# A gated delta-rule layer with a perceptron: statistics earlier in the set-up, norms scaled on ScalarE, the perceptron's layers one step sooner

## The chip, the cores and the metric

The kernel runs on one core of a Trainium2 chip. The time is that of the device in microseconds, the median of three runs. The core has TensorE (PE in the profile; PEld are its weight loads), VectorE (DVE), ScalarE (ACT), GpSimd (POOL) and SyncE (SP), which here only issues DMAs. Each engine takes its instructions in the order written; engines wait for each other by semaphores.

## The reference

Eight sequences of 512 tokens with 256 features (32-bit floats) pass through two layers, each `x = x + norm(layer(norm(x)))`, where norm takes off the mean over the features and divides by the root of the variance.

The first layer is a gated delta rule with 16 heads. Per head, `x` is projected to q, k and v (128 wide each), each passes a causal convolution of four taps and SiLU, and q and k are scaled to unit length. A state of 128 by 128 is decayed, corrected by k and v and read by q at each token:

```
M = M * exp(g_t);  M = M + k_t (v_t - k_t M) b_t;  o_t = q_t M
```

The outputs are normed, gated with SiLU(z) and projected back to 256 features, summed over heads.

The second layer is a perceptron 256 - 512 - 512 - 256 with biases and two ReLUs.

## The kernel before

**Set-up.** For each of the eight sequences `statistics_of_x(i)` (L869) takes mean and variance on VectorE from four chunks of 128 tokens and writes `shift` and `ve`; `root_of_x(i)` on GpSimd takes the root and multiplies the shift by it; ScalarE's `normed(i)` scales the chunks (Identity with scale and bias, L637); TensorE's `turn_x(i)` transposes them into one of four PSUM banks per half; ScalarE's `high_x(i)` copies the high part (L646), VectorE's `low_x(i)` subtracts it (L885). `gate_logits(i)` multiplies both parts with the gate weights, SP writes them to a scratch in HBM. The order on VectorE is: statistics 0; then, for each i, statistics i+1 and the low part of i. ScalarE goes: scaling i+1, high part of i. TensorE goes: turning i+1, logits of i. `shift`, `ve` and `rs` have three places, the input tiles four, so that SP loads sequence i+4 after the turning of i; after the export of sequence 1 it issues seven DMAs of constants (L378, L380). After the last logits a serial chain on VectorE works out the decays (`gate_decays`), and the first projections start.

**Running steps.** 128 pairs of head and sequence (`PAIRS`; the last eight are head 15) pass a software pipeline. Step a starts pair a (projection, convolution) and carries pairs a-1 to a-4 (triangular inverse by levels, state, output) further. Each engine has one written-out list of calls per step; `take_sum(i, p)` on ScalarE and `add(i, p)` on GpSimd add a pair's share to `attn`, which holds all sequences. Calls named `fill(i, a)` put other work at fixed places in these lists.

**Drain.** Steps 128 to 131 (called steps 0 to 3 here, step a minus `PAIRS`) end the pairs that are still on their way, and the fills put in the norms and the perceptron. For sequence b there are three norms: (0, b) of the first layer's result, (1, b) of the second layer's input, after the residual add, (2, b) of the perceptron's result. Each one is `statistics` and `variance` on VectorE, `root` on GpSimd (L548) and `normalise` on VectorE (L1084). The pieces 0 to 7 of sequence b (`norm_piece`) are placed in step b, and 8 and 9, the scaling into `xn`, in step b+1. Then TensorE's `turn_input(b)` transposes `xn`, ScalarE and VectorE split it (`turned_high`, `turned_low`), and TensorE runs `first_layer(b, n)`, `second_layer(b, n)` for four tiles n each and `third_layer(b)`. After each tile ScalarE's `hidden` applies bias and ReLU (L795), copies the high part (L798), and GpSimd's `hidden_low` subtracts it (L543). Tiles alternate between two PSUM banks, `g0` and `g1`, and so do the turnings of sequences 0 and 1. The weights are split into high parts on ScalarE (`high_weights`) and low parts on GpSimd (`low_weights(n)`, L538), one n in each of steps 0 to 2.

In the drain before, the turning and first layer of sequence 0 stand in step 1, its second layer and the turning of sequence 1 in step 2, the first layer of sequence 1 in step 3.

**Tail.** The third layer of sequence 0, then for b = 1 to 7: second layer of b, turning of b+1 in the middle, first layer of b+1, third layer of b. VectorE's `result(b)` adds the bias and takes the statistics; `finish(b)` scales and adds `x`; SP stores. The norms of sequences 4 to 7 are taken here.

Of the kernel before, what the change touches and what calls it, by code (L numbers as in the profile page):

```python
# [71 lines left out]
def delta_heads(nc, ctx, sem, allocate, w_heads, w_gates, a_log, dt_bias, conv_w, norm_w, w_out, identity, masks,  # L72
# [122 lines left out]
    x1_ready, xn_ready = sem("x1_ready"), sem("xn_ready")  # L195
# [3 lines left out]
    turned_in, xlo_ready, highs = sem("turned_in"), sem("xlo_ready"), sem("highs")  # L199
# [116 lines left out]


    order = [("turn", 0, kt) for kt in range(KT)] + [("h", 0, n) for n in range(HT)] + [("turn", 1, kt) for kt in range(KT)]
    for b in range(NSEQ):
        order += [("h", 2 * b + 1, n) for n in range(HT)]  # L320
        if b < NSEQ - 1:
            order += [("h", 2 * b + 2, n) for n in range(HT)]
    place = {use: k for k, use in enumerate(order)}
    norms_in_order = [(i, b) for b in range(4) for i in range(2)]
    for b in range(NSEQ):
        norms_in_order += [(2, b)] + [(i, b + 4) for i in range(2) if b + 4 < NSEQ]

    def turned_tile(b, kt):

        return sums_of(place["turn", b, kt]) if b < 2 else (flat(tr), bk[:, :])[kt]  # L330

    def norm_number(i, b):

        return norms_in_order.index((i, b))

    with nc.Block() as block:
        @block.sync
        def _(sp):
# [77 lines left out]
            sp.dma_start(w_raw[:, :, :].rearrange("p k n -> p (k n)").rearrange("p (k n) -> p k n", k=HT), w3).then_inc(w_in, DMA)  # L416
            sp.wait_ge(w_split, 4 * HEADS + 8)
            sp.dma_start(raw2[:, :, :], w2[:, KT:HT, :]).then_inc(second_in, DMA)
# [10 lines left out]
        def _(pool):  # L429
# [101 lines left out]
            def low_weights(n):  # L531

                raw = raw2 if n < 2 else w_raw
# [12 lines left out]
            def root(i, b):  # L546
                pool.wait_ge(var_done, norm_number(i, b) + 1)
                nc.gpsimd.tensor_tensor(rs[:, i, :], ve[:, i, :], halves[:, 1, :], ALU.pow).then_inc(root_done, 1)  # L548

            def fill(i, a):  # L550

                b = a - PAIRS
                if b >= 0:
                    if i == 0 and b:
                        hidden_low(b - 1, 0)
                        hidden_low(b - 1, 1)
                    elif i == 1:
                        root(0, b)
                    elif i == 2:
                        root(1, b)  # L560
                        if b:
                            hidden_low(b - 1, 2)
                    elif i == 3:
                        if b:
                            hidden_low(b - 1, 3)
                        if b < 3:
                            low_weights(b)
# [49 lines left out]
            for b in range(NSEQ):  # L617
                if b + 1 < NSEQ:
                    hidden_low(2 * b + 3, 0)
                root(2, b)  # L620
                if b + 1 < NSEQ:
                    for n in range(1, HT):
                        hidden_low(2 * b + 3, n)
                if b + 4 < NSEQ:
                    root(0, b + 4)
                if b + 2 < NSEQ:
                    for n in range(HT):
                        hidden_low(2 * b + 4, n)
                if b + 4 < NSEQ:
                    root(1, b + 4)  # L630

        @block.scalar
        def _(act):
# [127 lines left out]
            def high_weights(n):  # L761


                act.wait_ge(*((second_in, DMA * (n + 1)) if n < 2 else (w_in, DMA * (HEADS + 2))))
                for done in proj:
                    wait(act, done, min(PAIRS - 1 + n, PAIRS))
                for kt in range(KT):
                    hi, raw = (w2_of[n][:, 0, kt, :], raw2) if n < 2 else (w_hi[1][:, kt, :], w_raw)
                    nc.scalar.activation(hi, raw[:, kt, :], ACT.Copy).then_inc(highs, 1)

            def turned_high(b):
                for kt in range(KT):
                    if b < 2:
                        act.wait_ge(tile_done, place["turn", b, kt] + 1)
                    else:
                        act.wait_ge(turned_in, KT * (b - 2) + kt + 1)
# [5 lines left out]
            def hidden(layer, n):  # L782
                j, k = HT * layer + n, place["h", layer, n]
# [15 lines left out]

            def fill(i, a):  # L800
                if a == PAIRS + 1:
                    hidden(0, i - 1) if i else turned_high(0)
                if a == PAIRS + 2:
                    hidden(1, i - 1) if i else turned_high(1)

            def fill_last(i, a):
                if a == PAIRS + 3:
                    hidden(2, i)
                elif i == 0 and PAIRS <= a:
                    high_weights(a - PAIRS)  # L810

            for a in range(PAIRS + LAST_STAGE):
# [10 lines left out]
                fill_last(0, a)  # L823
# [4 lines left out]
                fill(1, a)  # L828
                fill_last(1, a)
                take(1, a - 1)  # L830
                convolve(K, a)
                fill(2, a)
                fill_last(2, a)
# [7 lines left out]
                fill(3, a)  # L841
                fill_last(3, a)
# [5 lines left out]
                fill(4, a)  # L848
            for b in range(1, NSEQ):
                for n in range(HT):  # L850
                    if n == HT - 2 and b + 1 < NSEQ:
                        turned_high(b + 1)
                    hidden(2 * b + 1, n)
# [776 lines left out]
```

## Time and profile before

| | |
|---|---|
| median of three runs | 2740.84 us (2740.29 to 2745.92) |
| profiled execution | 2742.43 us, its span 2740.6 us |
| TensorE busy | 2639.9 us, 96% of the span |
| VectorE | 2298.7 us, 84% |
| ScalarE | 2199.1 us, 80% |
| GpSimd | 2013.3 us, 73% |
| mean granted TensorE clock | 0.986 of 2.4 GHz |

Busy time is the sum of an engine's instructions. The shares are means over stages that differ much, so they have to be read by stage. A granted clock of 1.00 means 2.4 GHz throughout; 0.5 means 1.2 GHz. The median of the runs is 1.6 us below the profiled execution.

### The profile page before, as it was taken

What the parts mean: (1) busy time and instruction counts of PE and PEld (TensorE: products, weight loads), DVE (VectorE), ACT (ScalarE), POOL (GpSimd) and SP (SyncE); (2) the same over time, 40 slices, a digit from 0 to 9 for tenths busy, and PEclk for the clock granted to TensorE, in tenths of its full rate; (3) what the DMA queues carried; (4) which work ended last, traced back from release to release, by engine and by line L of the source; (5) the groups of instructions that cost most, each with busy time, mean ns of one, the idle gap of its engine ahead of it and who ended that gap; (6) DMA issues with size and microseconds to landing.
All of it is one profiled execution on the core that took longest, in us unless ns stands there. A gap on an engine that the chain in (4) does not pass through costs nothing.

```text
span 2740.6 us, 71042 instructions
## 1 busy us (share of the span) xinstructions
PE 2639.9 (96%) x23972; PEld 2315.8 (84%) x23972; DVE 2298.7 (84%) x4976; ACT 2199.1 (80%) x7380; POOL 2013.3 (73%) x1799
## 2 busy tenths in 40 slices
PE   5599999999999999999999999999999999997898
PEld 4488888888888888888888888888888888886687
DVE  4788888888888888888888888888888888887684
ACT  4588888888888888888888888888888888885343
POOL 3378778778777778777778777778777778775554
PEclk9899999999999999999999999999999999998999
DMA  5222222222222222222222222222222223220010
GB/s 205 90 79 101 88 86 94 97 76 103 86 80 101 88 86 95 93 79 103 85 89 94 83 90 96 87 87 101 79 95 94 82 92 103 98 75 30 16 47 32
DMA packets 77957, 238.82 MB, mean 87 GB/s; under 512 B 8480, under 2 KB 23712, under 8 KB 61472
## 3 DMA queue, kind: packets, MB, share of 16 engines
q1 hardware_dynamic: 77600, 234.26, 24.3%
q8 instruction: 199, 3.26, 0.5%
q14 instruction: 158, 1.29, 0.2%
HBM read 221.12 MB, written 13.11 MB: 85 GB/s over the span
## 4 chain that ended last, share of the span: by engine, by line
PE 90%; DVE 4%; POOL 2%; issue 2%; ACT 1%; DMA 0%; POOLq 0%; DVEq 0%; SPq 0%
PE pj L1284 26%; PE pj L1437 9%; PE tr L1291 9%; PE g L1331 8%; PE st L1393 5%; PE op L1413 4%; PE op L1414 4%; PE st L1423 4%; PE st L1400 3%; PE g L1465 3%; PE bk L1352 2%; PE bk L1363 2%; PE bk L1366 2%; PE bk L1383 1%; PE g L1352 1%
## 5 line engine op out<-in xcount | busy, mean ns | idle before, releaser
L935 DVE SCALAR_TENSOR_TENSOR conv<-pj,cw,conv 128x511 f32<-128x511 f32 (+2 forms) x1152 | 847.1, 745 | 50.3 <-ACT conv L675 36.4
L1284 PE MATMUL pj<-xt,w_hi 128*128 128x512 f32 x2048 | 683.6, 415 | 0.0
L493 POOL TENSOR_TENSOR kq<-kq,cum 128x512 f32<-128x512 f32 x256 | 441.6, 1745 | 0.0
L1284 PE MATMUL pj<-xt,w_lo 128*128 128x512 f32 x1024 | 403.9, 394 | 0.0
L522 POOL TENSOR_TENSOR inv<-inv,x 128x512 f32<-128x512 f32 x128 | 148.2, 1158 | 337.4 <-ACT inv L734 337.4
L1284 PEld LDWEIGHTS pj<-xt,w_hi 128*128 128x128 f32 x2048 | 347.9, 190 | 45.5
L675 ACT ACTIVATE conv<-pj,cw 128x512 f32<-128x512 f32 x384 | 265.9, 693 | 120.9 <-PE pj L1284 110.4
L1012 DVE TENSOR_TENSOR y<-bk,mask 128x256 f16<-128x256 f32 x512 | 216.3, 423 | 163.8 <-PE bk L1352 157.5
L529 POOL TENSOR_TENSOR attn<-attn,part 128x512 f32<-128x512 f32 x256 | 326.6, 1276 | 0.0
L694 ACT ACTIVATE squares_out<-tr 128x128 bf16<-128x128 f32 x1024 | 273.0, 300 | 46.7 <-PE tr L1291 46.7
L1437 PE MATMUL pj<-wo,yt 128*128 128x256 f32 x1024 | 285.5, 402 | 0.8 <-DVE yt L1065 0.8
L726 ACT ACTIVATE x<-bk 128x256 f16<-128x256 f32 x512 | 196.0, 383 | 112.2 <-PE bk L1366 101.1
L460 POOL TENSOR_TENSOR b<-b,f 128x512 f32<-128x512 f32 x128 | 146.9, 1148 | 159.8 <-DVE f L974 159.8
L1331 PE MATMUL g<-kq 128*128 128x256 f32 x1024 | 243.2, 381 | 0.0
L694 ACT ACTIVATION_READ_ACCUMULATOR squares_out<-tr 128x1 f32 x1024 | 235.6, 232 | 0.0
L1284 PEld LDWEIGHTS pj<-xt,w_lo 128*128 128x128 f32 x1024 | 192.9, 188 | 44.8
L669 ACT ACTIVATE u<-st,f 128x128 f32<-128x128 f32 x512 | 195.5, 382 | 43.0 <-PE st L1393 21.7
L757 ACT ACTIVATE part<-pj,oc 128x256 f32<-128x256 f32 x512 | 214.9, 476 | 11.1 <-POOL oc L516 2.1
L1393 PE MATMUL st<-r,inv 128*128 128x128 f32 x1024 | 215.6, 292 | 3.4 <-DVE r L1047 1.7
L1393 PEld LDWEIGHTS st<-r,inv 128*128 128x128 f32 x1024 | 164.3, 190 | 55.9 <-DVE r L1047 23.1
L1331 PEld LDWEIGHTS g<-kq 128*128 128x128 f32 x1024 | 185.7, 191 | 19.9
L1414 PE MATMUL op<-u,qk 128*128 128x128 f32 x1024 | 199.3, 277 | 0.0
(261 smaller groups left out, 7906.4 us busy)
## 6 DMA issues: line engine op xcount, KB each, us to landing
xt<-xt_scratch SPq DMA_DIRECT2D x126, 1024.0 KB, 4.8
decay<-decay_scratch SPq DMA_DIRECT2D x128, 256.0 KB, 5.2
cum<-cumdecay_scratch SPq DMA_DIRECT2D x128, 256.0 KB, 5.5
w_raw<-in_w_heads SPq DMA_DIRECT2D x16, 512.0 KB, 6.9
xt_scratch<-xt SPq DMA_DIRECT2D x8, 512.0 KB, 3.7
x_in<-in_x SPq DMA_DIRECT2D x8, 512.0 KB, 4.1
out<-kq SPq DMA_DIRECT2D x16, 256.0 KB, 2.2
kq<-in_x SPq DMA_DIRECT2D x6, 512.0 KB, 5.1
```

The costliest lines, as they stand in the source:

```text
L493: last = nc.gpsimd.tensor_tensor(part, part, of(cum, p)[:, :], ALU.mult)
L529: nc.gpsimd.tensor_tensor(rows, rows, part[:, 2 * i:2 * i + 2, :], ALU.add).then_inc(added[i], 1)
L675: nc.scalar.activation(conv[:, i, :], pj[:, i % 2, :], ACT.Copy, scale=cw[:, i, p // NSEQ, TAPS - 1:TAPS]).then_inc(pre[i], 1)
L694: last = nc.scalar.activation(squares_out[:, row, c, :], tr[:, c, :], ACT.Square, accum_out=of(sums, p)[:, row, c:c + 1])
L935: nc.vector.scalar_tensor_tensor(out=conv[:, i, j:SEQ], in0=pj[:, i % 2, 0:SEQ - j], scalar=cw[:, i, p // NSEQ, TAPS - 1 - j:TAPS - j], in ...
L1012: nc.vector.tensor_tensor(y[level][:, :, :].rearrange("p c (g two w) -> p c g two w", two=2, w=w)[:, :, :, 0, :], ps[:, 0:CH * HALF].rearr ...
L1284: last = nc.tensor.matmul(pj[:, i % 2, :], w[:, kt, cols], x_[:, kt, :], start=(n == 0), stop=(n == 3 * KT - 1))
L1291: last = nc.tensor.transpose(tr[:, c, :], src(c), ident[:, :])
L1331: last = nc.tensor.matmul((g0, g1)[c // 2][:, cols], of(kq, p)[:, 0, chunk(c)], of(kq, p)[:, :, chunk(c)], start=True, stop=True)
L1393: nc.tensor.matmul(st[:, 1, :], of(inv, p)[:, c, :], r[:, c, :], start=True, stop=True).then_inc(w_done, 1)
L1414: mm = nc.tensor.matmul(op[:, c, :], of(qk, p)[:, c, :], u[:, c, :], start=(c == 0), stop=True)
L1437: last = nc.tensor.matmul(pj[:, i, DM * (c % 2):DM * (c % 2) + DM], yt[:, chunk(c)], of(wo, p // NSEQ)[:, :], start=True, stop=True)
```

## The change

- **Set-up.** VectorE takes the statistics of sequences 0 and 1 first, then, for each i, the statistics of i+2 and the low part of i.
- **Scaling.** VectorE's `normalise` is gone. `variance` writes the negative mean to `shift` as well, `root` on GpSimd multiplies it by the root in a second operation, and ScalarE's new `normed(i, b)` scales the four chunks (Identity with scale and bias).
- **Placement of the norms.** (0, 0), (0, 1), (0, 2) have their statistics in steps -3, -1 and 0, and their scaling in steps -2, 0 and 1. (1, 0), (1, 1), (1, 2) have the residual add and statistics in steps -2, 0 and 1, and the scaling in steps -1, 1 and 2. The norms of sequences 3 to 7 are taken in the tail, in iteration b for sequence b+2.
- **Banks.** The turnings of sequences 0 and 1 go to the two halves of `pj` and no longer take places among the tiles' banks; the output projection of pairs 125 and 126 waits for their low parts.
- **Weights.** The second half of `w2` is loaded into `w_raw` and `w3` into `raw2` (it was the other way round). The weight splits 0 and 1 both stand in step 0; split 2 has its high part in step 1 and its low part in step 2.

The fills of the drain steps after the change (position in the list of the step in brackets, in the order of the step):

| step | TensorE | ScalarE, besides the norms | GpSimd, besides the roots |
|---|---|---|---|
| 0 | turning 0 (2), first layer 0 tile 0 (4) | weights 0 (1), 1 (2), turned_high 0 (3), hidden tile 0 (5) | low weights 0 (0), 1 (1), low part of tile 0 (3) |
| 1 | tiles 1 to 3 (0 to 2), turning 1 (3), second layer 0 tile 0 (4) | hidden tiles 1 (0), 2 (2), 3 and weights 2 (3), turned_high 1 (4), second layer's tile 0 (5) | low parts of 1 (0), 2 (1), 3 (2), second layer's 0 (3) |
| 2 | second layer tiles 1 to 3 (0 to 2), first layer of sequence 1, tiles 0 (3), 1 (4) | their hidden tiles (0, 2 to 5) | low parts 1 (0), 2 (1), 3 (2), sequence 1's 0, 1 and low weights 2 (3) |
| 3 | its tiles 2 (0), 3 (1), turning 2 (2), third layer of sequence 0 in two halves (3, 4) | hidden tiles 2 (0), 3 (2), turned_high 2 (5) | low parts 2 (0), 3 (1) |

ScalarE's `normed(0, .)` stands at position 0 of a step, after the copy of v and ahead of the output's squares, and `normed(1, .)` at position 1, after the gates. GpSimd's root of (0, .) stands at position 2 and that of (1, .) at position 0.

```diff
+    norms_in_order = [(0, 0), (1, 0), (0, 1), (0, 2), (1, 1), (1, 2), (2, 0)]
+    for b in range(1, NSEQ):
+        norms_in_order += [(i, b + 2) for i in range(2) if b + 2 < NSEQ] + [(2, b)]
...
+        return pj[:, kt, :] if b < 2 else (flat(tr), bk[:, :])[kt]
...
             def root(i, b):
                 pool.wait_ge(var_done, norm_number(i, b) + 1)
+                if b:
+                    pool.wait_ge(norm_done, norm_number(i, b - 1) + 1)
                 nc.gpsimd.tensor_tensor(rs[:, i, :], ve[:, i, :], halves[:, 1, :], ALU.pow).then_inc(root_done, 1)
+                pool.wait_ge(root_done, 2 * norm_number(i, b) + 1)
+                nc.gpsimd.tensor_tensor(shift[:, i, :], shift[:, i, :], rs[:, i, :], ALU.mult).then_inc(root_done, 1)
...
+            root(2, 0)
+            for b in range(1, NSEQ):
+                hidden_low(2 * b + 1, 0)
+                if b + 2 < NSEQ:
+                    root(0, b + 2)
+                for n in range(1, HT):
+                    hidden_low(2 * b + 1, n)
                 if b + 1 < NSEQ:
-                    hidden_low(2 * b + 3, 0)
+                    for n in range(HT):
+                        hidden_low(2 * b + 2, n)
+                if b + 2 < NSEQ:
+                    root(1, b + 2)
                 root(2, b)
...
+            def normed(i, b, chunks_=range(CH)):
+
+                act.wait_ge(root_done, 2 * norm_number(i, b) + 2)
+                if i == 1 and b:
+                    act.wait_ge(turned_in, KT * b)
+                for c in chunks_:
+                    src = norm_rows(i, b, c)
+                    last = nc.scalar.activation(xn[:, c, :] if i == 1 else src, src, ACT.Identity,
+                                                bias=shift[:, i, c:c + 1], scale=rs[:, i, c:c + 1])
+                last.then_inc(norm_done, 1)
...
+                hidden(2 * b + 1, 0)
+                hidden(2 * b + 1, 1)
+                normed(2, b - 1)
+                if b >= 2 and b + 1 < NSEQ:
+                    turned_high(b + 1)
+                hidden(2 * b + 1, 2)
+                if b + 2 < NSEQ:
+                    normed(0, b + 2)
+                hidden(2 * b + 1, 3)
                 if b + 1 < NSEQ:
                     for n in range(HT):
                         hidden(2 * b + 2, n)
+                if b + 2 < NSEQ:
+                    normed(1, b + 2)
+            normed(2, NSEQ - 1)
 
...
             statistics_of_x(0)
+            statistics_of_x(1)
             for i in range(NSEQ):
-                if i + 1 < NSEQ:
-                    statistics_of_x(i + 1)
+                if i + 2 < NSEQ:
+                    statistics_of_x(i + 2)
                 low_x(i)
...
+                    dve.wait_ge(norm_done, norm_number(i, b - 1) + 1)
+                nc.vector.tensor_scalar(shift[:, i, :], mv[:, i, :, 0], -1.0, None, ALU.mult)
                 nc.vector.tensor_scalar(ve[:, i, :], mv[:, i, :, 1], LN_EPS, None, ALU.add).then_inc(var_done, 1)
 
-            def normalise(i, b, chunks_, src, dst):
-                dve.wait_ge(root_done, norm_number(i, b) + 1)
-                for c in chunks_:
-                    last = nc.vector.tensor_scalar(dst(c), src(c), mv[:, i, c, 0:1], rs[:, i, c:c + 1],
-                                                   ALU.subtract, ALU.mult)
-                return last
...
             def finish(b):
+                dve.wait_ge(norm_done, norm_number(2, b) + 1)
                 for i in range(2):
-                    then(normalise(2, b, (2 * i, 2 * i + 1), lambda c: yo_half(i)[:, c % 2, :], lambda c: yo_half(i)[:, c % 2, :]))
                     nc.vector.tensor_tensor(yo_half(i), yo_half(i), attn[:, CH * b + 2 * i:CH * b + 2 * i + 2, :],
                                             ALU.add).then_inc(out_ready, 1)
...
+                if i < 2 and step in (-3, -1, 0):
+                    norm_piece(i, (-3, -1, 0).index(step))
+                if i >= 2 and step in (-2, 0, 1):
+                    norm_piece(i, (-2, 0, 1).index(step))
...
+            turned_low(2)
+            result(0)
+            for b in range(1, NSEQ):
+                if b + 2 < NSEQ:
+                    norm_piece(0, b + 2)
+                    norm_piece(1, b + 2)
+                finish(b - 1)
+                if b >= 2 and b + 1 < NSEQ:
+                    turned_low(b + 1)
+                if b + 2 < NSEQ:
+                    for n in range(2, 6):
+                        norm_piece(n, b + 2)
                 result(b)
-                finish(b)
-                if b + 2 < NSEQ:
-                    turned_low(b + 2)
-                if b + 3 < NSEQ:
-                    for n in (8, 9):
-                        norm_piece(n, b + 3)
-                if b + 4 < NSEQ:
-                    for n in range(8):
-                        norm_piece(n, b + 4)
+            finish(NSEQ - 1)
...
+                    if PAIRS - 3 <= p < PAIRS - 1:
+                        pe.wait_ge(xlo_ready, KT * (p - PAIRS + 3) + i + 1)
...
+                pe.wait_ge(norm_done, norm_number(1, b) + 1)
                 for kt in range(KT):
                     if b < 2:
-                        bank_free(place["turn", b, kt])
-                    elif b > 2:
-                        pe.wait_ge(xlo_ready, KT * (b - 3) + kt + 1)
+                        pe.wait_ge(part_taken[kt], PAIRS - 3 + b)
+                    elif b == 2:
+                        pe.wait_ge(*((yt_ready, PAIRS) if kt == 0 else (inv_raw, PAIRS)))
+                    else:
```

## Rows read from the trace of the kernel before

**Rows 1.** Engine busy by stage: stretch and length, busy us per engine, clock, DMA.
```profile
0.00:63.70 63.70, 38.24 (x161) 30.60 (x162) 26.49 (x98) 25.60 (x50) 24.83 (x41) 0.92 0.62 212
...
2449.20:2467.90 18.70, 18.70 (x180) 16.53 (x179) 16.34 (x36) 16.12 (x57) 15.11 (x15) 1.00 0.10 29
2467.90:2487.30 19.40, 13.21 (x146) 11.22 (x145) 16.77 (x49) 11.96 (x37) 13.87 (x13) 0.95 0.01 3
2487.30:2516.30 29.00, 21.81 (x139) 18.45 (x140) 19.10 (x44) 13.79 (x36) 13.59 (x12) 0.74 0.17 55
2516.30:2547.30 31.00, 23.40 (x107) 19.32 (x106) 19.14 (x40) 11.97 (x30) 15.25 (x14) 0.83 0.00 1
2547.30:2569.50 22.20, 14.19 (x88) 11.88 (x86) 13.99 (x40) 9.22 (x23) 14.87 (x13) 0.95 0.00 1
2569.50:2731.70 162.20, 158.45 (x864) 136.07 (x864) 105.16 (x239) 74.34 (x116) 83.28 (x67) 0.98 0.12 36
```

**Rows 2.** Chain of waits in the set-up: start, us, engine, tile, line.
```profile
36.86 1.32 DVE mstats L873 x4
...
38.95 1.02 POOL rs L587
...
40.27 2.07 ACT kq L637 x4
...
51.41 1.33 DVE mstats L873 x4
...
63.67 0.76 DVE k_tok L894
```

**Rows 3.** Engine busy over one turning and its logits, at two clocks.
```profile
42.39:49.00 6.61, 6.60 (x20) 5.26 (x20) 3.22 (x12) 2.37 (x5) 1.21 (x2) 0.56 0.40 160
49.67:53.56 3.89, 3.88 (x20) 3.00 (x20) 3.22 (x12) 0.91 (x2) 0.06 (x1) 1.00 0.34 138
```

**Rows 4.** SP's issues in the set-up, in order of time.
```profile
23.18 0.78 SPq L378 DMA_DIRECT2D cw<-in_conv_w  x1
...
27.67 0.43 SPq L355 DMA_DIRECT2D kq<-in_x  x1
```

**Rows 5.** DMA issues near 30.5 us: size and us to landing (sequence 7).
```profile
part<-in_x SPq DMA_DIRECT2D x1, 512.0 KB, 5.9
```

**Rows 6.** A running step in order of time: a mask and its reader.
```profile
2442.41 0.41 DVE L1012 TENSOR_TENSOR y<-g,mask 128x256 f16<-128x256 f32 x1
...
2442.92 0.28 PE L1363 MATMUL g<-y,x 128*128 128x64 f16 x4
```

**Rows 7.** VectorE groups by line, 2467.9 to 2740: busy us, mean ns, idle.
```profile
L1084 DVE TENSOR_SCALAR attn<-attn,mmv,rs 128x256 f32<-128x256 f32 x32 | 31.5, 1026 | 17.7 <-POOL rs L548 17.4
...
L1070 DVE BATCH_NORM_STATS2 mstats<-attn 128x6 f32<-128x256 f32 x64 | 24.0, 416 | 0.6
...
L1105 DVE TENSOR_TENSOR attn<-attn,x_in 128x512 f32<-128x512 f32 x16 | 10.6, 688 | 0.3
...
L1075 DVE BATCH_NORM_AGGREGATE mmv<-mstats 128x2 f32<-128x6 f32 x96 | 9.1, 157 | 0.8
```

**Rows 8.** Chain of waits in the drain.
```profile
2502.69 0.70 ACT e L795
...
2504.12 1.27 POOL cum_h L543
...
2528.32 2.76 PE g L1465 x12
...
2569.50 5.15 PE g L1465 x12
```

**Rows 9.** Drain in order of time: a weight split, TensorE's longest wait.
```profile
2489.52 2.59 POOL L538 TENSOR_TENSOR xt<-raw,xt 128x512 fp32r<-128x512 f32 x2
...
2569.50 0.77 PE L1465 MATMUL g<-h_hi,xt 128*128 128x512 f32 x1 [6.77 <-POOL last_h L543]
```

**Rows 10.** ScalarE groups by line: a table load.
```profile
L687 ACT ACT_TABLE_LOAD x1 | 1.3, 1283 | 0.0
```

More of the change, by code:

```diff
@@ L315, in yo_half, with tile_number, turned_tile, norm_rows @@
         return kq[2 + i][:, :, :].rearrange("p i t -> p (i t)")[:, 0:2 * DM].rearrange("p (c d) -> p c d", c=2)
[L318 to L330, printed above, removed]
+    def tile_number(layer, n):
+        return HT * layer + n
+    norms_in_order = [(0, 0), (1, 0), (0, 1), (0, 2), (1, 1), (1, 2), (2, 0)]
+    for b in range(1, NSEQ):
+        norms_in_order += [(i, b + 2) for i in range(2) if b + 2 < NSEQ] + [(2, b)]
     def norm_number(i, b):
         return norms_in_order.index((i, b))
+    def turned_tile(b, kt):
+        return pj[:, kt, :] if b < 2 else (flat(tr), bk[:, :])[kt]
+    def norm_rows(i, b, c):
+        return yo_half(c // 2)[:, c % 2, :] if i == 2 else attn[:, CH * b + c, :]
     with nc.Block() as block:
@@ new lines, in fill @@
+            def fill(i, a):
+                step = a - PAIRS
+                if i == 0 and step in (-2, 0, 1):
+                    normed(0, (-2, 0, 1).index(step))
+                if i == 1 and step in (-1, 1, 2):
+                    normed(1, (-1, 1, 2).index(step))
+                if step == 0:
+                    if i == 1:
+                        high_weights(0)
+                    elif i == 2:
+                        high_weights(1)
+                    elif i == 3:
+                        turned_high(0)
+                    elif i == 5:
+                        hidden(0, 0)
+                elif step == 1:
+                    if i == 0:
+                        hidden(0, 1)
+                    elif i == 2:
+                        hidden(0, 2)
+                    elif i == 3:
+                        hidden(0, 3)
+                        high_weights(2)
+                    elif i == 4:
+                        turned_high(1)
+                    elif i == 5:
+                        hidden(1, 0)
+                elif step == 2:
+                    if i == 0:
+                        hidden(1, 1)
+                    elif i == 2:
+                        hidden(1, 2)
+                    elif i == 3:
+                        hidden(1, 3)
+                    elif i == 4:
+                        hidden(2, 0)
+                    elif i == 5:
+                        hidden(2, 1)
+                elif step == 3:
+                    if i == 0:
+                        hidden(2, 2)
+                    elif i == 2:
+                        hidden(2, 3)
+                    elif i == 5:
+                        turned_high(2)
@@ L847, in _ @@
                 state_input(0, a - 2)
-                fill(4, a)
+                fill(5, a)
             for b in range(1, NSEQ):
[L850 to L853, printed above, removed]
+                hidden(2 * b + 1, 0)
[7 more added lines that the diff above has]
+                hidden(2 * b + 1, 3)
                 if b + 1 < NSEQ:
@@ L1096, in norm_piece @@
                         dve.wait_ge(done, PAIRS - NSEQ + b + 1)
-                    statistics(0, two, row)
+                    statistics(0, two, lambda c: norm_rows(0, b, c))
                     if n == 1:
@@ L1100, in norm_piece @@
                 elif n < 4:
-                    then(normalise(0, b, two, row, row))
-                elif n < 6:
+                    dve.wait_ge(norm_done, norm_number(0, b) + 1)
                     dve.wait_ge(of(x_loaded, b), DMA * (b // 2 + 1))
@@ L1170, in _ @@
                 gated(a - 4)
-                fill_low(a)
                 out_sums(a - 4)
@@ L1510, in fill @@
             def fill(i, a):
-                if a == PAIRS + 1:
-                    first_layer(0, i - 1) if i else turn_input(0)
-                if a == PAIRS + 2:
-                    second_layer(0, i - 1) if i else turn_input(1)
-                if a == PAIRS + 3 and i < HT:
-                    first_layer(1, i)
+                step = a - PAIRS
+                if step == 0:
+                    if i == 2:
+                        turn_input(0)
+                    elif i == 4:
+                        first_layer(0, 0)
+                elif step == 1:
+                    if i < 3:
+                        first_layer(0, i + 1)
+                    elif i == 3:
+                        turn_input(1)
+                    else:
+                        second_layer(0, 0)
+                elif step == 2:
+                    if i < 3:
+                        second_layer(0, i + 1)
+                    else:
+                        first_layer(1, i - 3)
+                elif step == 3:
+                    if i < 2:
+                        first_layer(1, i + 2)
+                    elif i == 2:
+                        turn_input(2)
+                    else:
+                        third_layer(0, (i - 3,))
             for a in range(PAIRS + LAST_STAGE):
```

173 lines of the change are left out of this document (66 added, 107 removed).

## The prediction

> **What bounds the kernel now.** I read the stages first (busy time of each engine in chosen stretches), then the chain of waits in the set-up and in the drain, then the engines in order of time around it. [rows 1] cut the span into parts with different limits. Up to 63.7 us (set-up: norm, turning and splitting of the eight sequences) no engine is busy for much over half of the time: 38.2 us of TensorE, about 26 us each of VectorE, ScalarE and GpSimd. A running step takes 18.70 us and TensorE is busy for all of them, with VectorE at 16.3, ScalarE at 16.1 and GpSimd at 15.1. In the four drain steps (2467.9 to 2569.5 us, 101.6 us together) TensorE is busy for 13.2 of 19.4, 21.8 of 29.0, 23.4 of 31.0 and 14.2 of 22.2 us, partly at a lower clock; nothing is saturated, so order and latency decide. From 2569.5 to 2731.7 us TensorE is busy 158 of 162 us: there its work decides, and the time at which this stretch begins sets the end.
>
> **Set-up: statistics two sequences ahead.** The chain [rows 2] goes round once per sequence: statistics on VectorE at 36.86, root on GpSimd at 38.95, scaling on ScalarE at 40.27 (2.07 us), turning on TensorE and the two splits, then the next statistics. From 36.86 to 51.41 it goes round twice, so 7.28 us each; every engine waits for the others. The loop closes through the order of two queues: VectorE takes statistics i+2 right after the low part of i, ScalarE scales i+2 ahead of the high part of i+1, and the low part of i+1 waits for that. One sequence more of lead opens it: what ScalarE scales ahead of the high part then had its statistics a whole low part earlier. The wait on the three-deep buffers (scaling of i-1 done) isn't binding. What is left is the slowest engine. ScalarE: 2.07 us of scaling and 0.9 of copies. VectorE: 3.2 us in a period [rows 3]. TensorE: 3.89 us for one turning and the twelve logit products at the full clock, 6.61 us where the granted clock was 0.56 (mostly the 1.2 GHz level) [rows 3]. In a period of 4 us TensorE would nearly always be at work, so I take the full clock.
>
> Then the loads are next in line. SP issues those of sequences 6 and 7 behind seven small constants, 4.5 us of issue time (23.18 to 27.67, [rows 4]); they wait for the low part of sequence 1, which now follows that of sequence 0 by VectorE's 3.2 us instead of 7.28, so the first leaves at about 19 instead of 23.18. So load 6 leaves at about 23.4 and load 7, behind the next export, at about 25. Load 7 took 5.9 us [rows 5], and lands at about 31. In-order VectorE will stall on it. Before, the time from the last statistics to the first step of the gate chain was 63.67 - 51.41 = 12.3 us [rows 2]; after it is 31 + 12.3 = 43.5, plus about 2 because sequences 5 and 6 still queue on ScalarE and TensorE in front of 7. That gives 45.5 to 46, and a gain of 17.5 us. Bounds: at the slow TensorE clock (6.6 of 7.28 us per period, six periods) 4 us; with all at 3.9 us, 20. Behind it the serial gate chain on VectorE, the first products and the first steps move forward as a block.
>
> **Norms in the last running steps.** These steps have no slack on TensorE, and the others come just in time: a mask on VectorE begins at 2442.41 and lasts 0.41, and the product that reads it starts at 2442.92 [rows 6]. What is inserted ahead of such a pair is thus mostly seen by TensorE. Per norm VectorE gets four statistics (0.416), four aggregations (0.157) and two small writes: 2.4 us; the two residual adds are 0.69 each [rows 7]. Step -3: 2.4. Step -2: 2.4 + 1.4 = 3.8, and 2.07 on ScalarE. Step -1: 2.4, and 2.07 on ScalarE. Sum 8.6 + 4.1 = 12.7 us. Lower bound 0 (VectorE idles 2.4 us in each step [rows 1], so all of it could find a gap), upper bound 12.7. I take 9, near the upper end, since [rows 6] shows no gap where the pieces stand; only ScalarE's share, put where TensorE has other products ready, I count at two thirds or less. GpSimd's three pairs of root and shift (1.3 us each from 38.95 to 40.27, [rows 2]) fit its 3.6 idle us per step [rows 1] and I count them as nothing; uncovered they would be 3.9 us.
>
> **The drain.** Removed: VectorE's scaling, 1026 ns an operation on the attention rows [rows 7], and the wait for GpSimd's root in front of each; VectorE's queue no longer stands still while the step's own chain (state, residual, correction) is behind it. Moved: layer tiles and turnings one step sooner. Added: ScalarE's scaling and the second pair of weight splits in step 0. A hidden tile costs ScalarE and the hop to GpSimd 1.43 us and GpSimd 1.27 us; a second-layer tile 2.76 us on TensorE at the full clock [rows 8]; a weight split 2.59 us on GpSimd [rows 9].
> Step 0: ScalarE gets the scaling of sequence 1 ahead of the squares and of b's high part, some 1.5 us on TensorE; GpSimd gets two weight splits (5.2 us) ahead of the inverse, but that had waited for VectorE's norm anyway. I make it 19.4 + 2.2 = 21.6 us.
> Step 1: ScalarE's work is 13.8 [rows 1] + two scalings 4.1 + one more tile 1.35 = 19.3 us in one queue, with some 2.5 us in it waiting for the root that GpSimd takes only after the output norm. The last 3.8 us of the queue lie behind the residual, so that comes at about 18; then residual, add, correction and its copy (about 3.5 us with hops), the inverse on GpSimd (1.2), the fourth low part behind it (1.27), and the second-layer tile (2.76) that stands in TensorE's queue in front of the last solve: 28 us, against 29.0.
> Step 2: TensorE has three second-layer tiles (8.3), two first-layer ones of half the size (2.8) and some 7 us of the step's own (23.4 of before [rows 1] less four tiles, a turning and what the lower clock added); the tiles lie between the links of the state chain and cover them: 18 us of work, 19.3 with the gaps, against 31.0.
> Step 3 with the third layer of sequence 0 (first part of the old tail): 12.8 us against 22.2, since the wait of 6.77 us for GpSimd's last low part [rows 9] is gone: roots of sequence 3 no longer stand in front of it, and its hidden tile is done one step sooner.
> Sum 81.7 against 101.6: 19.8 us sooner. Bounds: at the floor of the longest queue in each step (19.4 + 22 + 17 + 11) 32 us; if only the 6.77 us go and the eight microseconds of scaling in steps 0 to 2 show in full, -1.5 us. I take the middle, as it was worked out queue by queue. The swapped targets of the two weight loads are free: both leave as soon as the last split is done and land before ScalarE asks for them.
>
> **The tail.** The turning of sequence 2 is already done (-0.9) and the first tile, 5.15 us at the lower clock after the wait, becomes 2.76 [rows 8] (-2.4). In each of the sequences 1 to 5 ScalarE now has the scaling of sequence b+2 ahead of the fourth hidden tile; that tile frees its bank about 0.8 us late for the second first-layer tile: +4 (bounds 0 to 7). At the end ScalarE scales four pieces (2.07) after root and shift (1.3 instead of 1.0), where VectorE scaled in pairs between its adds: +1.0 (bounds 0.3, the longer root alone, and 2.4, with the scaling in full). Together +1.7 us.
>
> **Sum.** -17.5 + 9 - 19.8 + 1.7 = -26.6 us. The profiled execution took 2742.43 us (span 2740.6), so 2715.8 for one like it; it is 1.6 us above the median of the runs, 2740.84, and on that scale the forecast is 2714 us.
>
> **Rivals.**
> *The drain's gain is eaten* (14%): the running steps pay 12.7 and steps 1 and 2 give only 6 to 8. For it: ScalarE's queue of 19.3 us in step 1. Against it: before, most of steps 1 and 2 was waiting. Only set-up is left: 2723.
> *The set-up stays near its old period* (7%), by the slow clock or late loads: gain 5 instead of 17.5, 2727. Against it: TensorE no longer rests for half of each period, and the loads took 6 us with the DMA engines under the same exports.
> *Nothing opens in the set-up* (3%): another edge closes the same loop; 2732. I find none.
> *More is hidden* (8%): the running steps absorb the norms, the drain comes to its floor: 2740.8 - 17.5 - 25 = 2698.
> *Slower* (5%): in steps -2 to 2 six scalings stand in ScalarE's in-order queue, each waiting for a root from GpSimd's. If each holds the copies that TensorE waits for as long as the hold of 6.77 us [rows 9] plus its own 2.07, that is 53 us instead of the 12 counted: 2755. It decides from about 6.4 us a scaling on. Against it: most roots are taken a step earlier than their scaling.
> *Table loads* (3%): The load ahead of the first step's SiLU took 1.28 us and is the only one from there to the end [rows 10]; ScalarE scaled before it only. If the scaling function weren't in the table of the steps, each of the six scalings there would bring two loads, 15 us, and those between the tail's tiles about 12 more: 2742, no change. The Trainium skill (ScalarE: Activation LUTs, "Table sets: the hidden batching unit") says that cheap functions, identity among them, are in every set; by that rule there is no load and the sum stays. No row here shows this function under the second table. By the price that the page gives (2.66 us a switch, drain included) the rival would be about 2770, an estimate.
>
> **Numbers.** Forecast 60%, 2714 us. Less than 0.2% (5.5 us) is about what a measurement of this kernel can't tell from no change. Faster: 60 + 14 + 7 + 3 + 8 = 92%; same 3%; slower 5%. The range runs from the better case, 2698, to the set-up that opens nothing, 2732.
>
> **What would show it.** Set-up: the statistics of sequence 7 at about 31 us instead of 51.4, VectorE waiting for a DMA there, the gate chain's start at 45 to 46. Running: the three steps before the drain at 20 to 23 us instead of 18.7, with TensorE waiting for VectorE's masks and convolutions. Drain: steps of about 21.6, 28, 19 and 13 us, step 1 ending on GpSimd's low part. Tail: second layer of sequence 1 starting without a wait, about 23.7 us per sequence. Wrong, if TensorE's wait in the drain grows behind ScalarE's scaling, if a period in the set-up stays over 6 us, or if a table load stands among the steps.

## The result and the profile after

| | before | forecast | after |
|---|---|---|---|
| median of five runs | 2740.83 us | 2714 us (2698 to 2732) | 2729.9 us |
| ratio to before, 95% interval | | | 0.9958 [0.9947, 0.9969] |
| span of the profiled execution | 2740.6 us | | 2730.0 us |

The change gains 10.9 us, not 26.6. The sign was right, but over half of the gain is missing. That the time lies in the range is luck: the end at 2732 stood for a set-up that opens nothing, and the set-up did open; what is missing was lost elsewhere. The steps are cut where TensorE takes their first solve (step 3: its output product), up to 0.4 us beside the cuts of [rows 1]. The spans split up so:

| stretch | before | after | difference | forecast |
|---|---|---|---|---|
| start to step -3 | 2411.64 | 2396.98 | -14.7 | -17.5 |
| steps -3, -2, -1 | 18.69, 18.87, 18.69 | 21.07, 21.07, 31.05 | +16.9 | +9 |
| steps 0, 1, 2, 3 | 19.7, 28.7, 30.7, 22.5 | 24.1, 30.3, 21.5, 13.1 | -12.6 | -19.8 |
| tail | 171.1 | 170.85 | -0.25 | +1.7 |

First the stages of the changed kernel, as in [rows 1]: stretch and length, busy us (and instructions) of TensorE, its weight loads, VectorE, ScalarE and GpSimd, then the granted clock, share of the DMA engines and GB/s.

```profile
0.00:47.20 47.20, 32.95 (x161) 26.77 (x162) 26.42 (x98) 25.65 (x50) 24.87 (x41) 1.00 0.83 286
...
2418.05:2439.12 21.07, 19.37 (x180) 16.69 (x178) 18.62 (x39) 18.29 (x61) 15.46 (x15) 1.00 0.25 89
2439.12:2470.17 31.05, 21.91 (x180) 18.37 (x179) 19.67 (x55) 18.16 (x60) 16.07 (x17) 0.84 0.05 18
2470.17:2494.28 24.11, 17.38 (x160) 14.48 (x158) 19.73 (x49) 15.46 (x45) 21.63 (x21) 0.87 0.19 67
2494.28:2524.53 30.25, 22.06 (x145) 18.16 (x144) 10.29 (x30) 18.21 (x46) 11.83 (x12) 0.84 0.00 1
2524.53:2546.01 21.48, 18.57 (x95) 15.55 (x94) 2.94 (x8) 12.56 (x31) 10.68 (x10) 0.98 0.01 2
2546.01:2559.15 13.14, 12.21 (x85) 10.85 (x84) 4.31 (x7) 7.92 (x21) 9.99 (x9) 1.00 0.00 1
```

Step -1 stands out: 31.05 us in which no engine is busy for more than 22, at a granted clock of 0.84. In step 0 GpSimd is busy for 21.6 of 24.1 us. The set-up now keeps the DMA engines busy for 83% (62% in [rows 1]).

The set-up in order of time, VectorE's statistics of sequences 6 and 7 and the gate chain's start, then SP's issues of the two loads (against [rows 2, 4, 5]); in brackets the idle time before an instruction and what ended it:

```profile
30.77 1.40 DVE L933 BATCH_NORM_STATS2 mstats<-kq 128x6 f32<-128x256 f32 x4 [4.61 <-DMA kq<-in_x]
...
34.88 1.41 DVE L933 BATCH_NORM_STATS2 mstats<-part 128x6 f32<-128x256 f32 x4 [0.83 <-DMA part<-in_x]
...
47.18 0.75 DVE L954 TENSOR_SCALAR k_tok<-op,dtb 128x512 f32<-128x512 f32 x1 [3.67 <-PE op L1289]
```

```profile
24.92 0.43 SPq L356 DMA_DIRECT2D kq<-in_x  x1
...
26.42 1.12 SPq L356 DMA_DIRECT2D part<-in_x  x1
```

VectorE stalls on the loads, as forecast, and the gate chain starts 16.5 us sooner (63.67 to 47.18).

Step -1 in order of time:

```profile
2440.30 0.16 DVE L1142 TENSOR_SCALAR ve<-mmv 128x4 f32<-128x4 f32 x1
...
2442.47 1.23 POOL L461 TENSOR_TENSOR b<-b,f 128x512 f32<-128x512 f32 x1 [2.76 <-DVE f L1035]
...
2446.22 0.60 ACT L726 ACTIVATE gate<-pj 128x512 f32<-128x512 f32 x1
...
2447.89 3.40 POOL L494 TENSOR_TENSOR kq<-kq,cum 128x512 f32<-128x512 f32 x2
...
2451.25 1.01 POOL L551 TENSOR_TENSOR rs<-ve,halves 128x4 f32<-128x4 f32 x1
...
2452.33 0.20 POOL L553 TENSOR_TENSOR shift<-shift,rs 128x4 f32<-128x4 f32 x1
...
2452.57 2.07 ACT L816 ACTIVATE xn<-attn,shift,rs 128x256 f32<-128x256 f32 x4 [5.74 <-POOL shift L553]
2454.55 0.81 ACT L769 ACTIVATE part<-pj,oc 128x256 f32<-128x256 f32 x2
...
2455.46 1.19 PE L1331 MATMUL pj<-xt,w_hi 128*128 128x512 f32 x2 [7.01 <-issue]
```

VectorE has the variance of (1, 0) at 2440.46. GpSimd takes its root at 2451.25, 10.8 us later, because the root stands in its list behind the scaling of q and k. GpSimd was idle until 2442.47, but it waited there for the input of another call, which stands ahead of the root. ScalarE's scaling (`normed`, L816) waits 5.74 us for it; behind the scaling stands the copy of the output projection's sum (`take_sum`, L769), and TensorE's projection of q needs the bank that this copy frees: it starts after 7.01 idle us, at the lower clock (1.19 us for two products; 0.71 us for the same two 13 us earlier).

### The profile page after: what moved, and what is told of

Read it like the earlier page. It is cut to its first block, busy times and chain, and to the rows that moved or that the text cites. A ratio compares the mean times of both kernels' runs of the same rounds, so it can differ in the third digit from the quotient of the medians.

```text
span 2730.0 us, 71108 instructions
## 1 busy us (share of the span) xinstructions
PE 2636.8 (97%) x23972; PEld 2308.8 (85%) x23972; DVE 2244.3 (82%) x4904; ACT 2248.2 (82%) x7476; POOL 2019.0 (74%) x1823
## 4 chain that ended last, share of the span: by engine, by line
PE 90%; DVE 4%; issue 2%; ACT 2%; POOL 1%; DMA 0%; DVEq 0%; SPq 0%; ACTq 0%; POOLq 0%
PE pj L1331 26%; PE pj L1486 9%; PE tr L1338 9%; PE g L1378 8%; PE st L1440 5%; PE op L1460 4%; PE op L1461 4%; PE st L1470 4%; PE st L1447 3%; PE g L1513 2%; PE bk L1399 2%; PE bk L1410 2%; PE bk L1413 2%; PE pj L1513 1%; PE bk L1430 1%
## 5 line engine op out<-in xcount | busy, mean ns | idle before, releaser
L769 ACT ACTIVATE part<-pj,oc 128x256 f32<-128x256 f32 x512 | 215.4, 477 | 9.9 <-issue 2.1
L1378 PEld LDWEIGHTS g<-kq 128*128 128x128 f32 x1024 | 185.0, 191 | 19.8
```

Of the source, the lines that this page charges most:

```text
L1378: last = nc.tensor.matmul((g0, g1)[c // 2][:, cols], of(kq, p)[:, 0, chunk(c)], of(kq, p)[:, :, chunk(c)], start=True, stop=True)
```

## The experiments

Each is compared with runs of the kernel before on the same chip; the ratio to before is what counts across them (that of the changed kernel is 0.9958; 0.001 is 2.7 us). An interval is about 0.0013 either way, 3.6 us, so between two experiments a difference of less than some 5 us isn't clear from the ratios alone. The steps' lengths in the profiles repeat much better: step -3 took 21.04 to 21.08 us in all twelve kernels that share its code.

**The root, or the scaling's place.** e1 moves GpSimd's call, e2 ScalarE's. In the cuts of code here and below, some lines taken out at the old places are left out.

```diff
 # e1, GpSimd: root(1, 0) at the end of step -2
-                    if step in (-1, 1, 2):
-                        root(1, (-1, 1, 2).index(step))
+                    if step in (1, 2):
+                        root(1, (1, 2).index(step) + 1)
...
                 elif i == 3:
+                    if step == -2:
+                        root(1, 0)
...
 # e2, ScalarE: normed(1, 0) in step -1 at fill 2 instead of fill 1, behind both take_sum
+                if i == 2 and step == -1:
+                    normed(1, 0)
```

> Changed kernel, but GpSimd takes the root and shift of (1, 0) at the end of step -2 (behind the second add) and not in step -1 behind the scaling of q and k. Theory A (the root's place in GpSimd's queue holds ScalarE's scaling by 5.74 us, and TensorE's projection stands behind it): ScalarE's wait for the shift goes, step -1 comes from 31 to about 22 us, the time to about 2720 (2729.9 less 9 to 10). Rival B (step -1 is long by the added work of VectorE and ScalarE itself): under 3 us gained, 2727 or more. Rival C (step -1 gets shorter, but the drain gives the gain back, as its order was set by that delay): step -1 at 22 us and the four drain steps longer by 6 or more, 2727 to 2730.

> Changed kernel, but ScalarE's scaling of (1, 0) stands two places later in step -1, behind the copies of the output projection's sum and the first convolution tap of q; GpSimd's root stays where it is. Theory A (what costs is ScalarE's queue standing still ahead of the copies that TensorE waits for, wherever the root is taken): nearly the same gain as with the early root, step -1 at 22 to 23 us, 2720 to 2723. Rival B (added work): no gain, 2729 to 2731, since the same work stays in the step. Rival D (GpSimd's 1.3 us of root and shift ahead of the low part of b is what delays the step): also no gain.

Measured: e1 0.9921 [0.9907, 0.9934], e2 0.9932 [0.9919, 0.9944]; so some 10 and 7 us faster than the changed kernel. Step -1 of e1, its window and then ScalarE's scaling:

```profile
2438.08:2461.41 23.33, 19.61 (x180) 16.57 (x178) 19.68 (x55) 17.96 (x60) 16.18 (x17) 1.00 0.07 24
```

```profile
2445.66 2.07 ACT L818 ACTIVATE xn<-attn,shift,rs 128x256 f32<-128x256 f32 x4
```

The same of e2, with TensorE's longest wait:

```profile
2439.40:2464.49 25.09, 20.86 (x179) 18.22 (x178) 19.91 (x55) 18.05 (x60) 16.09 (x17) 0.93 0.07 23
```

```profile
2452.92 2.08 ACT L816 ACTIVATE xn<-attn,shift,rs 128x256 f32<-128x256 f32 x4 [1.99 <-POOL shift L553]
...
2455.59 0.29 PE L1401 MATMUL g<-t,b_hi 128*128 128x64 f16 x4 [3.09 <-ACT t L739]
```

Theory A holds. With the root early the wait is gone, the clock stays at 1.00 and the step takes 23.33 us; B falls, and so does C, as the drain's steps keep their lengths (24.12, 30.30, 21.41, 13.14). With the root left late and the scaling later, ScalarE still waits 1.99 us, and now the copies of a mask's product stand behind it, so step -1 takes 25.09, not the 22 to 23 expected. D falls too: the root stayed where it was, and the step still came down by 6 us. The wait costs by what is queued behind it.

**The two halves of the change.**

> Kernel before, with only the set-up's statistics two sequences ahead. By the inverse's start on GpSimd the changed kernel is 15.6 us ahead at the first pair and 14.7 at pair 122: theory (the lead is kept to the end, since the running steps and the drain don't depend on it): 2740.8 - 14.7 = 2726. Rival (part of the lead is lost before the drain by loads that come no sooner): 2730 or more. So the rest of the change would together cost 4 us.

> Changed kernel with the set-up of before (statistics one sequence ahead). Theory (the two parts are independent): 2729.9 + 14.7 = 2744.6, so slower than the kernel before by about 4 us: the three last running steps cost 17 us and the drain gives back 12.6. Rival (the parts depend on each other, the later start of the changed kernel's steps shifts transfers against them): 2740 or less, or 2748 or more.

e3 (in the kernel before, only the order of `statistics_of_x` and `low_x` as in the change): 0.9940 [0.9927, 0.9954], 16.4 us faster than before. e4 (the changed kernel with the old order of these calls): 1.0014 [1.0005, 1.0023], 3.8 us slower than before. The parts are independent within what the runs can tell. Norms, scalings and layers together cost time as they were placed: the interval of e4 lies above 1. By the ratios the set-up alone beats the whole change by 5 us, though the two intervals overlap.

**Roots one step sooner everywhere, and three other places in the drain.** All rest on e1.

```diff
 # e5, GpSimd, fill 3, ahead of the low part of the step
-                    if step == -2:
-                        root(1, 0)
+                    if step in (-2, 0, 1):
+                        root(1, (-2, 0, 1).index(step))
 # e6, GpSimd, step 1: fill 1 instead of fill 2
+                    if step == 1:
+                        hidden_low(0, 3)
 # e7, VectorE, step 0: after the residual
+                    if n == 4 and b == 1:
+                        variance(0, 2)
 # e8, ScalarE, step 1: fill 1 instead of fill 0
+                if i == 1 and step == 1:
+                    normed(0, 2)
+                    hidden(0, 1)
```

> e1 (ratio 0.9921), and the roots of (1, 1) and (1, 2) also taken one step sooner, behind the second add and not behind the output norm of steps 1 and 2. In the changed kernel ScalarE waits 0.60 us (step 1) and 2.33 us (step 2) for these shifts. Theory A (the same mechanism as in step -1, only smaller): both waits go, step 2 comes from 21.5 to about 19.5 us, the whole 2 to 3 us sooner, ratio 0.9911 to 0.9913. Rival (TensorE's second-layer tiles set steps 1 and 2, ScalarE has time there): within 0.5 us of e1, ratio 0.992.

e5: 0.9921 [0.9908, 0.9935], as e1. Both waits are gone in its trace, and steps 1 and 2 keep their lengths (30.5 and 21.2). So these two waits cost nothing, as the rival forecast. Its reason, that TensorE's tiles set both steps, isn't shown: step 1 ends on a low part of GpSimd's, as e6 shows next.

> e1, and in step 1 GpSimd takes the low part of the fourth hidden tile ahead of the add and the inverse, not behind them (its input is there at 2511.2, GpSimd idles 4.5 us in front of the inverse). In the changed kernel TensorE waits 2.29 us for it and then runs the second-layer tile in 5.46 us instead of 2.76. Theory (the wait, and the lower granted clock that comes with it): 2.3 us if the tile still runs at the lower clock, up to 5 us if it doesn't; ratio 0.9903 to 0.9913. Rival (the tile starts sooner, but TensorE's next links wait for ScalarE's and VectorE's chain at the end of step 1 anyway): under 1 us, 0.992.

e6: 0.9910 [0.9896, 0.9924], 3 us better than e1; its four runs (2719.5 to 2721.0 us) lie below all of e5, e7 and e8 on the same chip (2721.4 and more). Step 1 takes 25.50 us instead of 30.30. The end of step 1 in the changed kernel, in order of time, and two rows of its chain of waits (start, us, engine, tile, line):

```profile
2516.75 1.15 POOL L523 TENSOR_TENSOR inv<-inv,x 128x512 f32<-128x512 f32 x1 [4.50 <-ACT inv L746]
2517.87 1.26 POOL L544 TENSOR_TENSOR last_h<-conv,v_tok_h 128x512 fp32r<-128x512 f32 x1
...
2519.28 0.76 PE L1513 MATMUL g<-h_hi,xt 128*128 128x512 f32 x1 [2.29 <-POOL last_h L544]
```

```profile
2519.28 5.46 PE g L1513 x12
...
2526.11 2.74 PE g L1513 x12
```

In e6 the same place in order of time, and the step's window:

```profile
2503.00 1.27 POOL L544 TENSOR_TENSOR last_h<-conv,v_tok_h 128x512 fp32r<-128x512 f32 x1 [0.43 <-ACT v_tok_h L811]
...
2508.46 0.47 PE L1517 MATMUL g<-h_hi,xt 128*128 128x512 f32 x1
```

```profile
2485.81:2511.31 25.50, 19.83 (x146) 16.69 (x145) 9.45 (x29) 18.18 (x46) 11.93 (x12) 0.91 0.00 1
```

Without the wait of 2.29 us the tile starts right behind the solve and isn't at the lower clock any more: it is done 2.85 us later, at the end of the step. 4.8 us of step 1 hung on where one low part stood.

> e1, and in step 0 VectorE takes the variance of (0, 2) only behind the residual and the low parts, so not while GpSimd splits the weights. In the changed kernel its two writes of 128x4 take 1.13 and 1.30 us there (0.17 and 0.16 in step -1), and TensorE waits 1.91 us for the state's update behind them. Theory (a small VectorE operation with its operands in SBUF that meets a GpSimd operation ends with it; the state chain waits for that): the update 2.2 us sooner, of which about 1 shows, since GpSimd's own queue is full until 2489.6; step 0 at about 23, ratio 0.9917. Rival (GpSimd's queue alone sets step 0): no gain, 0.992. In both the two writes are at 0.2 to 1.3 us wherever they meet another GpSimd operation.

e7: 0.9921 [0.9907, 0.9934], no gain in the runs; step 0 takes 23.36 instead of 24.12 us, 0.76 of the 1 expected. Step 0 of the changed kernel in order of time, then VectorE in e7:

```profile
2484.41 2.49 POOL L539 TENSOR_TENSOR xt<-w_raw,xt 128x512 fp32r<-128x512 f32 x2
...
2484.57 1.13 DVE L1141 TENSOR_SCALAR shift<-mmv 128x4 f32<-128x4 f32 x1
2485.62 1.30 DVE L1142 TENSOR_SCALAR ve<-mmv 128x4 f32<-128x4 f32 x1
2486.84 0.34 DVE L1092 SCALAR_TENSOR_TENSOR m<-m,cum,st 128x128 f32<-128x128 f32 x1
...
2487.23 0.49 PE L1447 MATMUL st<-m,kq 128*128 128x128 f32 x2 [1.91 <-DVE m L1092]
```

```profile
2482.74 0.25 DVE L1143 TENSOR_SCALAR shift<-mmv 128x4 f32<-128x4 f32 x1
2482.90 0.16 DVE L1144 TENSOR_SCALAR ve<-mmv 128x4 f32<-128x4 f32 x1
```

The mechanism is there, but small in the whole.

> e1, and in step 1 ScalarE's scaling of (0, 2) and the second hidden tile stand behind the output's squares, copy of b and the state input, not ahead of them. In the changed kernel TensorE waits 3.14 us in step 1 until these squares free the output's bank, and GpSimd 3.15 us for the output norm. Theory (3.3 us of ScalarE's added work stand in front of what the step's own chain needs): TensorE's wait goes, step 1 from 30.3 to 27 or 28 us, ratio 0.9908 to 0.9913. Rival (what is put later comes late for the first-layer tiles and the gates, as ScalarE's queue of 19 us is the step's floor): within 0.7 us of e1.

e8: 0.9922 [0.9908, 0.9935]. Step 1 takes 29.09, 1.2 us less. TensorE's wait for the output's bank (3.14 us in the changed kernel, 2.06 in e1) is gone, but the one for the copy of a mask's product grows from 1.25 us in e1 to 3.12. The runs show no gain; the rival is nearer.

**What was left: the weights in step 0, the set-up's loads, the tail.** All rest on e6.

```diff
 # f1, GpSimd, step 0: fill 3 instead of fill 1
+                    if step == 0:
+                        low_weights(1)
 # f3, SP, the seven constants
-                if i == 1:
+                if i == 3:
 # f4, ScalarE, tail
                 hidden(2 * b + 1, 2)
+                hidden(2 * b + 1, 3)
                 if b + 2 < NSEQ:
                     normed(0, b + 2)
-                hidden(2 * b + 1, 3)
```

> e6 (ratio 0.9910), and in step 0 GpSimd takes the weight split 1 behind the inverse and the second add, not between the low part of b and the first add. In the changed kernel GpSimd is busy 21.6 of the 24.1 us of step 0 and idles 2.3 us right after it. Theory (GpSimd's two weight splits, 5 us ahead of the inverse, are what makes step 0 longer than its forecast of 21.6): step 0 from 24.1 to 21.6 to 22.2 us, step 1 as before, ratio 0.9902 to 0.9905. Rival (VectorE's state and residual set the inverse, GpSimd's queue only follows): step 0 under 0.5 us shorter, 0.991.

f1: step 0 takes 21.81 us, as the theory said, with GpSimd busy for 18.6:

```profile
2462.67:2484.48 21.81, 16.51 (x160) 13.84 (x159) 17.44 (x48) 15.44 (x45) 18.62 (x19) 0.95 0.24 74
```

The ratio, 0.9911 [0.9897, 0.9924], doesn't show these 2.3 us: in the profiles the last steps of f1 start 1.0 us later than those of e6 and its tail takes 0.5 us longer, and the rest lies within the interval.

> e6, and in the set-up SP issues the seven constants behind the export of sequence 3, not of sequence 1, so behind the loads of 6 and 7. In the changed kernel they take 5.7 us of issue time (19.18 to 24.88), load 7 leaves at 26.42 and VectorE waits 4.61 and 0.83 us for loads 6 and 7. Theory (these loads bound the set-up after the change): load 7 leaves at about 21 and lands at about 29, the statistics of 7 start at 29 to 30 instead of 34.9, the gate chain at 42 to 43 instead of 47.2; 4 to 5 us sooner, ratio 0.9892 to 0.9896. Rival (the transfers themselves are shared among the DMA engines, so the loads land no sooner, or TensorE's logits queue behind): under 1.5 us, 0.9905 or more.

f3: 0.9905 [0.9889, 0.9920], 1.4 us better than e6, within the uncertainty. Load 7 leaves at 24.63, only 1.7 us sooner; its statistics start at 31.67 instead of 34.88, and the gate chain at

```profile
44.86 0.75 DVE L958 TENSOR_SCALAR k_tok<-op,dtb 128x512 f32<-128x512 f32 x1 [3.95 <-PE op L1293]
```

against 48.38 in e6 and 47.18 in the changed kernel; of that 2.3 us are left at step -3. So the constants' place is worth some 2 us in the trace, half of the 4 to 5 expected, and by the runs the rival (under 1.5 us) isn't excluded; what bounds the set-up then was not tried.

> e6, and in the tail ScalarE's scaling of sequence b+2 stands behind the fourth hidden tile and not ahead of it. The forecast counted 0.8 us per sequence for that place (4 us in all); in the changed kernel a sequence takes 23.55 us instead of some 23.1, and TensorE waits 0.39 us for ScalarE's tile ahead of the second first-layer tile. Theory (that place costs about 0.5 us in each of five iterations): 2 to 2.5 us sooner, ratio 0.9901 to 0.9903, a sequence at about 23.0. Rival (the scaling then holds the first-layer tiles instead, or the turning of the next sequence): the same time within 0.7 us.

f4: 0.9931 [0.9919, 0.9944], 5.7 us slower than e6. A sequence takes 24.35 us instead of 23.55. TensorE's wait among the first-layer tiles, ahead of the second one in the changed kernel and of the third one in f4:

```profile
2595.53 0.50 PE L1513 MATMUL g<-x_hi,w_hi 128*128 128x512 f32 x1 [0.38 <-ACT conv L804]
```

```profile
2585.77 0.51 PE L1517 MATMUL g<-x_hi,w_hi 128*128 128x512 f32 x1 [1.20 <-ACT e L808]
```

The rival holds, and more: the second tile no longer waits, but the scaling now stands ahead of the copy that frees the bank for the third, which waits three times as long. Its place in the change was the better one.

> All edits of e1, e6, e7, e8, f1 and f3 together. If their gains in the steps add up (e6: step 1 by 4.8 us; f1: step 0 by 2.3; e7: step 0 by 0.76, mostly covered by f1; e8: step 1 by 1.2; f3: start of the last steps by 2.3): e6's 0.9910 less 5.5 to 6.5 us, so a ratio of 0.9886 to 0.9890, faster than the changed kernel by some 19 us. If they don't add up because the next queue takes their place (ScalarE's in step 1, TensorE's clock after shorter waits): 0.990 to 0.991, no faster than e6 by what the runs can tell.

g1: 0.9885 [0.9869, 0.9902], 31.5 us faster than before and some 20 faster than the changed kernel; the lowest ratio of all. Step 0 takes 21.84; step 1 takes 26.5, a microsecond more than in e6, so e8's edit doesn't add to e6's.

## Why the prediction failed, step by step

- **Set-up, -17.5: right, a little large, with two misses that partly cancel.** The gate chain starts 16.5 us sooner. Load 7 was mis-sized: it took 8.4 us to land, not the 5.9 of [rows 5], and left at 26.4 instead of 25, so the statistics of 7 start at 34.88 instead of 31. From there to the gate chain it takes 12.3 us as before; the 2 us added for queues in front of 7 weren't there. At the first pair's inverse 15.6 us are left, since six products of a projection ran at the lower clock (2.73 us; 1.49 before); another 0.9 is lost little by little over 120 steps, and no run tells why.
- **The last running steps, +9: the step that failed.** Of GpSimd's three pairs of root and shift the prediction says that they "fit its 3.6 idle us per step [rows 1] and I count them as nothing". They fit, but the root of (1, 0) stands where the list puts it, 10.8 us after its input, and ScalarE's queue stood still for it. With that one root moved (e1) the three steps take 21.08, 21.06 and 23.33 us, 9.2 more than before (2.4, 2.2 and 4.6): the remaining terms were right in sum. The hold cost 7.7 us in step -1 and some 10 us in the runs; with it the three steps cost 16.9, more than the prediction's upper bound of 12.7, which had no term for a wait. It was the mechanism of the rival *Slower*, one scaling of six; against it stood that "most roots are taken a step earlier than their scaling", which is true of (0, .) and not of (1, .). The other two late roots, in steps 1 and 2, cost nothing (e5). The outcome is nearest the rival *The drain's gain is eaten*: the drain gave 12.6 and the running steps took 16.9, though not by ScalarE's queue in step 1, which that rival named.
- **The drain, -19.8: the way right, 7.2 us too large.** Step 0, 24.1 for 21.6: the second weight split was not hidden behind what "had waited for VectorE's norm anyway"; f1 gives the 2.3 us back. Step 1, 30.3 for 28: it does end on the low part, but the tile behind it ran at the lower clock, 5.46 us for 2.76 (the terms that the prediction names for step 1 add up to 26.7, not to 28). Step 2, 21.5 for 19.3: TensorE is busy for 18.6, as counted, and the gaps are 2.9 instead of 1.3; no experiment was made for these. Step 3, 13.1 for 12.8: right.
- **The tail, +1.7: 2 us better.** The first tile at the full clock gave 2.2 of its 2.4, and the end cost 1.1 for the forecast 1.0. The scalings, forecast at +4, are the mis-sized term: with them and without the turning (-0.9) the stretch from the first hidden tile of sequence 1 to that of 7 was to grow by 3.1 us, and it grew by 0.7, from 139.1 to 139.8.
- **Table loads: none.** ScalarE scales with Identity under the second table, and the only load from the first step on is the one of [rows 10]. The groups by line of ScalarE:

```profile
L816 ACT ACTIVATE xn<-attn,shift,rs 128x256 f32<-128x256 f32 x32 | 16.6, 591 | 21.9 <-POOL shift L553 21.9
...
L699 ACT ACT_TABLE_LOAD x1 | 1.3, 1283 | 0.0
```

The Trainium skill (ScalarE: Activation LUTs, "Table sets: the hidden batching unit") has identity in every set; the trace agrees.

## What to carry to other kernels

Where work moves to another engine and then needs a result from a third, look up where in that engine's list the result is made, against the time its input is ready and what is queued behind the one who waits; the idle share of the step didn't show it here. A wait just ahead of a TensorE tile can cost twice its length, when the tile then runs at the lower clock: the wait of 2.29 us in step 1 cost 4.8. Time the parts of a change alone: here one part was worth 16 us and the other minus 4, until two moved calls (e1, e6) made it a gain of some 8.

## What the runs showed of the hardware

VectorE's two writes of 128x4 took 0.17 and 0.16 us where GpSimd was idle, and 1.13 and 1.30 us where it was splitting weights: the second ended with the split (2486.92 and 2486.90). The product of TensorE that waited for the state behind them came 1.91 us late. I had priced these writes by their length alone. The Trainium skill (SBUF — State Buffer, "Who interferes with whom") says that VectorE and GpSimd share a pair of ports as an exclusive lock, that `tensor_scalar` is among the operations that can enter the modes that take it, and that whoever issues first holds it for the whole instruction while the other one blocks; the rows agree.
